# Leaky slope ahead of one exponential, split over VectorE, ScalarE and GpSimd, in the soft layer of a graph network

## The diff under test

One exponential replaces two. The leaky slope is taken ahead of it, on the scores, in the form `max(s1 + 0.8 * s2, 0.2 * s1)` or `relu(0.8 * s1 + 0.8 * s2) + 0.2 * s1`; the bias of the exponential adds `0.2 * s2` and the shift. VectorE takes the first form for the last 10 (or 11) column tiles of a step in one `scalar_tensor_tensor`. ScalarE takes the Relu of the second form for the first six column tiles, and GpSimd adds `0.2 * s1` to it in a `tensor_tensor`, 128x768. VectorE's maximum over the whole row is gone; its clip and multiply stays. `0.2 * s1` is computed once a pass. The weights have three buffers instead of two. ScalarE and VectorE each work one step ahead with their part of the scores.

```diff
--- before.py
+++ after.py
@@ -405,21 +405,28 @@
     firsts = (0, 17, 33)
     widest = max(widths) * P
     rounds = (NW - 1) // 6
+    near = 6 * P
     with ExitStack() as st:
         def sb(name, shape, dt=f32):
             return st.enter_context(nc.sbuf_tensor(f"soft_{name}", shape, dt))
 
         s1_row = sb("s1_row", [P, widest])
         counts = sb("counts", [P, 3, widest])
-        exps = sb("exps", [P, 2, 2, widest])
-        weights = sb("weights", [P, 2, widest])
+        s1_fifth = sb("s1_fifth", [P, widest])
+        above = sb("above", [P, 2, near])
+        scores = sb("scores", [P, 2, widest])
+        weights = sb("weights", [P, 3, widest])
         shift = sb("shift", [P, 2, NW])
         ps = st.enter_context(nc.psum_tensor("soft_ps", [P, 6, 512], f32))
         sem = nc.alloc_semaphore
         counts_in = [sem(f"soft_counts_in{s}") for s in range(3)]
         s1_in = [sem(f"soft_s1_in{p}") for p in range(3)]
         shifts_done = sem("soft_shifts_done")
-        larger = sem("soft_larger")
+        fifth_done = sem("soft_fifth_done")
+        above_done = sem("soft_above_done")
+        near_done = sem("soft_near_done")
+        far_done = sem("soft_far_done")
+        turn = sem("soft_turn")
         exp_done = sem("soft_exp_done")
         weighed = sem("soft_weighed")
         summed = sem("soft_summed")
@@ -443,7 +450,8 @@
                     wide = widths[p] * P
                     if p > 0:
 
-                        sp.wait_ge(exp_done, NW * p)
+                        sp.wait_ge(far_done, 2 + NW * p)
+                        sp.wait_ge(above_done, NW * p)
                     sp.dma_start(s1_row[:, 0:wide], s1_dram[firsts[p] * P:firsts[p] * P + wide].partition_broadcast(P)).then_inc(s1_in[p], 16)
                     with sp.Fori(0, rounds) as i:
                         for r in range(6):
@@ -452,22 +460,32 @@
 
             @block.vector
             def _(dve):
+                def far(p, w, n, b):
+                    wide = widths[p] * P
+
+                    dve.wait_ge(exp_done, n + 1)
+                    nc.vector.scalar_tensor_tensor(scores[:, b, near:wide], s1_row[:, near:wide], shift[:, 0, bass.ds(w, 1)],
+                                                   s1_fifth[:, near:wide], ALU.add, ALU.max).then_inc(far_done, 1)
+
                 def weigh(p, n, b, s, count):
+                    here = weights[:, b, 0:widths[p] * P]
+                    dve.wait_ge(counts_in[s], 16 * count)
+                    dve.wait_ge(exp_done, 2 + n + 1)
+                    nc.vector.scalar_tensor_tensor(here, here, 1.0, counts[:, s, 0:widths[p] * P], ALU.min, ALU.mult).then_inc(weighed, 1)
+
+                def fifth(p):
                     wide = widths[p] * P
-                    here = weights[:, b, 0:wide]
-                    dve.wait_ge(exp_done, n + 1)
-
-                    dve.wait_ge(summed, n + 1)
-                    nc.vector.tensor_tensor(here, exps[:, b, 0, 0:wide], exps[:, b, 1, 0:wide], ALU.max).then_inc(larger, 1)
-                    dve.wait_ge(counts_in[s], 16 * count)
-                    dve.wait_ge(larger, 2 + n + 1)
-                    nc.vector.scalar_tensor_tensor(here, here, 1.0, counts[:, s, 0:wide], ALU.min, ALU.mult).then_inc(weighed, 1)
+                    dve.wait_ge(s1_in[p], 16)
+
+                    dve.wait_ge(near_done, 2 + NW * p)
+                    nc.vector.tensor_scalar(s1_fifth[:, 0:wide], s1_row[:, 0:wide], 0.2, None, ALU.mult).then_inc(fifth_done, 1)
+                    dve.wait_ge(fifth_done, p + 1)
 
                 def clear(p):
                     nc.vector.memset(ps[:], 0.0).then_inc(cleared, 1)
 
                 def take(p):
-                    dve.wait_ge(summed, 2 + NW * (p + 1))
+                    dve.wait_ge(summed, 3 + NW * (p + 1))
                     full = widths[p] // 3
                     of = ps[:, 0:full, 0:3 * (D + 1)]
                     to = acc[:, firsts[p]:firsts[p] + 3 * full].rearrange("p (b n) f -> p b (n f)", n=3)
@@ -479,38 +497,68 @@
                     dve.wait_ge(taken, 2 * (p + 1))
 
                 dve.sem_inc(weighed, 3)
-                dve.sem_inc(larger, 2)
-                nc.vector.tensor_scalar(shift[:, 0], s_nodes[:, :, 1], top[:, 2:3], None, ALU.add).then_inc(shifts_done, 1)
+                dve.sem_inc(far_done, 2)
+                nc.vector.tensor_scalar(shift[:, 0], s_nodes[:, :, 1], 0.8, None, ALU.mult).then_inc(shifts_done, 1)
                 nc.vector.tensor_scalar(shift[:, 1], s_nodes[:, :, 1], 0.2, top[:, 2:3], ALU.mult, ALU.add).then_inc(shifts_done, 1)
+                dve.wait_ge(shifts_done, 2)
                 for p in range(3):
                     n0 = NW * p
                     clear(p)
+                    fifth(p)
+                    far(p, 0, n0, n0 % 2)
                     with dve.Fori(0, rounds) as i:
                         for r in range(6):
                             n = n0 + 6 * i + r
-                            weigh(p, n, (n0 + r) % 2, (p + r) % 3, 2 * i + (n0 + r) // 3 + 1)
+                            far(p, 6 * i + r + 1, n + 1, (n0 + r + 1) % 2)
+                            weigh(p, n, (n0 + r) % 3, (p + r) % 3, 2 * i + (n0 + r) // 3 + 1)
                     n = n0 + NW - 1
-                    weigh(p, n, n % 2, p % 3, n // 3 + 1)
+                    weigh(p, n, n % 3, p % 3, n // 3 + 1)
                     take(p)
+
+            @block.gpsimd
+            def _(pool):
+                def add(n, b):
+                    pool.wait_ge(above_done, n + 1)
+
+                    pool.wait_ge(exp_done, n + 1)
+                    pool.sem_inc(turn, 1)
+                    nc.gpsimd.tensor_tensor(scores[:, b, 0:near], above[:, b], s1_fifth[:, 0:near], ALU.add).then_inc(near_done, 1)
+
+                pool.sem_inc(near_done, 2)
+                for p in range(3):
+                    n0 = NW * p
+                    pool.wait_ge(fifth_done, p + 1)
+                    with pool.Fori(0, rounds) as i:
+                        for r in range(6):
+                            add(n0 + 6 * i + r, (n0 + r) % 2)
+                    add(n0 + NW - 1, (n0 + NW - 1) % 2)
 
             @block.scalar
             def _(act):
-                def both(p, w, n, b):
+                def part(w, n, b):
+
+                    act.wait_ge(near_done, n + 1)
+                    nc.scalar.activation(above[:, b], s1_row[:, 0:near], ACT.Relu, scale=0.8, bias=shift[:, 0, bass.ds(w, 1)]).then_inc(above_done, 1)
+
+                def exp(p, w, n, b, b3):
                     wide = widths[p] * P
-                    row = s1_row[:, 0:wide]
-                    at = bass.ds(w, 1)
-                    act.wait_ge(larger, n + 1)
-                    nc.scalar.activation(exps[:, b, 0, 0:wide], row, ACT.Exp, bias=shift[:, 0, at])
-                    nc.scalar.activation(exps[:, b, 1, 0:wide], row, ACT.Exp, scale=0.2, bias=shift[:, 1, at]).then_inc(exp_done, 1)
-
+                    act.wait_ge(near_done, 2 + n + 1)
+                    act.wait_ge(far_done, 2 + n + 1)
+
+                    act.wait_ge(summed, n + 1)
+                    nc.scalar.activation(weights[:, b3, 0:wide], scores[:, b, 0:wide], ACT.Exp, bias=shift[:, 1, bass.ds(w, 1)]).then_inc(exp_done, 1)
+
+                act.sem_inc(exp_done, 2)
                 act.wait_ge(shifts_done, 2)
                 for p in range(3):
                     n0 = NW * p
                     act.wait_ge(s1_in[p], 16)
+                    part(0, n0, n0 % 2)
                     with act.Fori(0, rounds) as i:
                         for r in range(6):
-                            both(p, 6 * i + r, n0 + 6 * i + r, (n0 + r) % 2)
-                    both(p, NW - 1, n0 + NW - 1, (n0 + NW - 1) % 2)
+                            part(6 * i + r + 1, n0 + 6 * i + r + 1, (n0 + r + 1) % 2)
+                            exp(p, 6 * i + r, n0 + 6 * i + r, (n0 + r) % 2, (n0 + r) % 3)
+                    exp(p, NW - 1, n0 + NW - 1, (n0 + NW - 1) % 2, (n0 + NW - 1) % 3)
 
             @block.tensor
             def _(pe):
@@ -520,14 +568,14 @@
                         ins = nc.tensor.matmul(place(m), weights[:, b, m * P:(m + 1) * P], win(wh, w), start=False, stop=False, skip_group_check=True)
                     ins.then_inc(summed, 1)
 
-                pe.sem_inc(summed, 2)
+                pe.sem_inc(summed, 3)
                 for p in range(3):
                     n0 = NW * p
                     pe.wait_ge(cleared, p + 1)
                     with pe.Fori(0, rounds) as i:
                         for r in range(6):
-                            sums(p, 6 * i + r, n0 + 6 * i + r, (n0 + r) % 2)
-                    sums(p, NW - 1, n0 + NW - 1, (n0 + NW - 1) % 2)
+                            sums(p, 6 * i + r, n0 + 6 * i + r, (n0 + r) % 3)
+                    sums(p, NW - 1, n0 + NW - 1, (n0 + NW - 1) % 3)
 
 
 class NodeSpans:
```

## The program it belongs to

```python
Wh = h @ W.T
s1 = Wh @ a1
s2 = Wh @ a2
e = jax.nn.leaky_relu(s1[rows] + s2[cols], negative_slope=NEG_SLOPE)
e = e - jnp.max(e)
exp_e = jnp.exp(e)
sum_exp = jax.ops.segment_sum(exp_e, rows, num_segments=N)
alpha = exp_e / (sum_exp[rows] + EPS)
h_prime = jax.ops.segment_sum(alpha[:, None] * Wh[cols], rows, num_segments=N)
return jax.nn.elu(h_prime)
```

## Baseline

| | us |
|---|---|
| median of 3 executions | 8758.8 |
| lowest, highest | 8752.98, 8762.77 |
| profiled execution, its own time | 8761.81 |
| its span | 8759.6 |

### Its profile

How to read it: one execution, slowest core, us unless ns; L and a number is a source line. 1 busy time by engine, 2 the same in 40 slices (tenths; PEclk the granted TensorE clock), 3 DMA queues, 4 the chain that set the end, 5 groups by cost and what they waited for, 6 DMA issues and landing times. The chain is left out here.

```text
span 8759.6 us, 191100 instructions
## 1 busy us (share of the span) xinstructions
PE 7466.4 (85%) x51209; PEld 5709.8 (65%) x51210; DVE 5960.6 (68%) x12397; ACT 4971.3 (57%) x9108; POOL 3435.0 (39%) x4082
## 2 busy tenths in 40 slices
PE   4999999978859999899999988888888888888885
PEld 3665666667759998566666655555666666666664
DVE  7888998989984445555555555555666666666666
ACT  3666666688857776444444443344555555555553
POOL 0000000000000000566666666664666666666665
PEclk8999999999989999899999987778999999999997
DMA  3333333366646664222222211112444444444444
GB/s 109 138 135 135 138 137 137 137 216 225 224 145 183 183 184 120 79 65 66 65 64 65 65 50 48 47 47 71 137 138 136 138 138 137 139 139 137 138 139 116
DMA packets 454736, 1074.63 MB, mean 123 GB/s; under 512 B 91899, under 2 KB 165036, under 8 KB 435237
## 3 DMA queue, kind: packets, MB, share of 16 engines
q1 hardware_dynamic: 325386, 755.88, 26.7%
q0 software_dynamic: 129280, 317.93, 13.2%
HBM read 848.26 MB, written 225.19 MB: 123 GB/s over the span
## 5 line engine op out<-in xcount | busy, mean ns | idle before, releaser
L2280 POOL DMA_INDIRECT att_kv_rows<-kv_dram,att_stage x1616 | 1615.5, 1000 | 867.0 <-issue 467.0
L2018 POOL DMA_INDIRECT conv_rows<-y_dram,conv_stage x1616 | 1555.4, 963 | 812.6 <-issue 409.7
L696 PE MATMUL conv_part<-conv_msgs,conv_hot 128*128 128x256 f32 x3232 | 932.6, 441 | 0.0
L875 PEld LDWEIGHTS att_mlp<-mlp_w,mlp_hid 128*128 128x128 f32 x6272 | 886.1, 225 | 9.4
L875 PE MATMUL att_mlp<-mlp_w,mlp_hid 128*128 128x128 f32 x6272 | 878.7, 308 | 0.0
L2051 PEld LDWEIGHTS conv_w_ps<-conv_w,conv_hid 100*128 100x128 f32 x3248 | 462.7, 220 | 597.9 <-DVE conv_msgs L2117 370.0
L1983 ACT ACTIVATE conv_hid<-conv_hid_ps 100x512 f32<-100x512 f32 x408 | 243.6, 597 | 1047.3 <-PE conv_hid_ps L2046 1047.3
L2103 DVE TENSOR_TENSOR conv_t<-conv_rows,conv_harm 128x384 f32<-128x384 f32 x404 | 226.1, 560 | 860.6 <-DMA conv_rows<-y_dram,conv_stage 860.3
L696 PEld LDWEIGHTS conv_part<-conv_msgs,conv_hot 128*128 128x128 f32 x3232 | 698.2, 227 | 103.9
L2051 PE MATMUL conv_w_ps<-conv_w,conv_hid 100*128 100x128 f32 x3248 | 550.6, 321 | 245.4 <-DVE conv_msgs L2117 243.0
L236 PE MATMUL count_ps<-count_cols,count_rows 128*128 128x392 bf16 x3920 | 730.1, 331 | 9.0 <-DVE count_cols L202 9.0
(11 more groups left out here) (286 smaller groups left out, 15664.9 us busy)
## 6 DMA issues: line engine op xcount, KB each, us to landing
c_dram<-count_counts SPq DMA_DIRECT2D x392, 392.0 KB, 2.4
mean_counts<-c_dram SPq DMA_DIRECT2D x343, 448.0 KB, 3.4
soft_counts<-c_dram SPq DMA_DIRECT2D x98, 1024.0 KB, 4.8
mlp_feats<-in_feats SPq DMA_DIRECT2D x405, 192.0 KB
soft_counts<-c_dram SPq DMA_DIRECT2D x49, 1088.0 KB, 5.0
w_dram<-mlp_w SPq DMA_DIRECT2D x208, 256.0 KB
att_w_rows<-w_dram SPq DMA_DIRECT2D x208, 256.0 KB, 2.8
att_lanes<-lo_dram SPq DMA_DIRECT2D x404, 128.0 KB
```

Of the source, the lines that this page charges most:

```text
L696: ins = nc.tensor.matmul(part, c.hot[:, s, t, :], rows[:, t, :], start=half == 0 and t == 0, stop=half == 1 and t == T - 1)
L875: ins = nc.tensor.matmul(self.w_ps[:, t * D:(t + 1) * D], self.hid[:, n, t * P:(t + 1) * P], self.w1[:, n, :], start=False, stop=t == T - ...
L2018: pool.indirect_dma_start(rows[:, s, t, :], None, y_dram, bass.IndirectOffsetOnAxis(ap=stage[:, s, t:t + 1], axis=0)).then_inc((gathered[s ...
L2280: pool.indirect_dma_start(kv_rows[:, s, t, :], None, kv_dram, bass.IndirectOffsetOnAxis(ap=stage[:, s, t:t + 1], axis=0)).then_inc((gather ...
```

## Forecast, written ahead of the run

VectorE was taken to bound the stage, with GpSimd's time added: 568 + 261 - 22 = 807 us, plus 20 us, 827 against 704 before. Growth of about 120 us gave 8880 us, range 8815 to 8950 us.

## On the chip

New time over old: 1.0136, so slower.

The changed kernel takes 8873.85 us (median of 6 runs, 8868.99 to 8882.94), against 8756.73 us (6 runs) for the kernel before on the same chip. The ratio is 1.0136, with a 95% interval of 1.0123 to 1.0149: slower, by about 117 us.

A forecast was written before the change was run, and what follows sets the result against it.

The forecast's parts named there:

- What bounds the stage: Soft layer's stage before the change: VectorE is the bound, two operations a step, 686 us in 147 steps, idle 18 us.
- VectorE's own work: VectorE's passes in the stage, GpSimd's time not counted, fall to 3.8 or 4.0 us a step, 568 us in all.
- GpSimd's addition: GpSimd's work in each step of the stage at 768 columns takes about 1.77 us, 261 us in all.
- Added, not overlapped: In the stage GpSimd's time adds to VectorE's, with some 0.15 us a step hidden: 568 + 261 - 22 = 807 us.
- Starts and ends: 20 us in the stage for starts, ends and three passes for a fifth of the row: 827 against 704 us.
- The other side: Stage: GpSimd's additions don't hold VectorE's; TensorE bounds at about 4.1 us a step, kernel 8660 us; chance of faster 0.12.
- The rest of the change: The third buffer of weights only removes 4 us of waiting; nothing outside the stage changes.

## Afterwards

### Why the prediction was right

The prediction was 8880 us with a range of 8815 to 8950 us; measured were 8873.85 us, slower as forecast. The main cause: in the soft layer's stage a VectorE pass that reads two tensors from SBUF and a GpSimd addition that reads SBUF do not run at the same time, so GpSimd's work is added to the engine that already bounds the stage. With VectorE's second tensor taken from PSUM instead and all else kept, the kernel took 8662 us (0.9875 of before) instead of 8874 us (1.0136 of before, on another chip), and VectorE's passes in the stage summed to 573.9 instead of 802.7 us. That kernel read 128 columns of ones in PSUM over and over in place of the counts and of `0.2 * s1`, so the place of the tensor and its repetition were not tried apart. With the addition cut from 768 columns to 8 and VectorE's tensors left in SBUF, the kernel took 8661 us (0.9871 of before): it is the length of GpSimd's work that costs the time.

The Trainium skill states in "SBUF — State Buffer", section "Who interferes with whom", that a VectorE instruction with two SBUF inputs contends with a GpSimd instruction that reads SBUF, that the shared ports are an exclusive lock, and that the order of issue decides which of the two is blocked. The runs agree: the multiply took 3.91 us beside an addition and 2.28 us alone, and an addition of 8 columns, 0.19 us at the shortest, took 2.18 us on average beside such passes. The recorded durations still overlap a little, by 0.27 us for each addition of 768 columns, so here the sum of the two was an upper bound.

Step by step:

- **What bounds the stage.** VectorE was taken as the bound, with 686 us in two passes and 18 us idle. Right: VectorE is as full after the change, and TensorE waits longer for it, 245.6 against 142.7 us.
- **VectorE's own work.** Expected 568 us. When GpSimd did not hold it, its two passes summed to 573.9 us (second tensor in PSUM) and 576.1 us (GpSimd adding 8 columns). Right to 1.5%. The new pass was put at 1.49 us (the slope used gives 1.48) and takes 1.54 us.
- **GpSimd's addition.** Scaled from 2.07 us for 896 columns to 1.77 us for 768, it measured 1.83 us on average undisturbed, 268.6 us in all instead of 261, because part of its time does not shrink with the columns (8 columns still take 0.19 us).
- **Added, not overlapped.** Expected: the sum less 0.15 us a step, 807 us. Measured: 802.7 us. The part that is hidden was sized too small: (268.6 - (802.7 - 573.9)) / 147 = 0.27 us a step. That took 18 us off the sum, while VectorE's own work was 6 us and GpSimd's additions 8 us longer than expected. That the sum is right to 4 us is in part luck: the three misses nearly cancel.
- **Starts and ends.** 20 us were added without a working, for a stage of 827 us; from 1790 us to the end of the last copy it is 825 us. The growth was called about 120 us, and 110.7 us were measured. Most of the difference comes from the other side: the stage before took 715 us by the same measure, not the 704 us that the prediction set against it. The 704 us are the two passes and the waits ahead of them alone, and leave out the clears and copies between the three passes over the columns (5.2, 6.5 and 1.0 us), while the 20 us after the change had room for them.
- **The other side.** Had nothing been held, the prediction saw 8660 us, about 100 us less than before, with TensorE as the bound at 4.1 us a step. With VectorE's second tensor in PSUM the kernel took 8662 us on a chip where before took 8774 us, 112 us less. TensorE, once a pass over the columns had started, never waited there: its only waits were at the three starts (52.7 us), and its busy time fell from 579.6 to 550.9 us. But VectorE had no gap either and went through a step of 16 tiles in 3.66 us. Both engines were full, and no run tells which of them set that pace. The 4.1 us hold only with the starts and ends counted in (598 us, from 1790 to 2388 us, in 147 steps).
- **The rest of the change.** The prediction gave the third buffer 4 us and put nothing on the single exponential. With the slope taken by VectorE for all tiles, so that only the slope ahead of a single exponential, the order of work and the third buffer were left of the change, the kernel took 0.9984 (0.9974 to 0.9993) of before. ScalarE lost half of its exponentials there; its waits for VectorE came to 94.5 us in the kernel before and to 362 us there, so this was off the path. The 12 us (10.5 us in the profile of the stage) fit a step that is 0.07 us shorter, as VectorE's neighbouring passes no longer depend on each other. The parts were not tried one by one, so this share of the account is argued and not shown.

What decided it was one pair of rows from another stage of the kernel before: the same VectorE addition at 3.00 us and at 1.08 us. The prediction read the second as VectorE's own time, rightly, but without seeing why: it met an addition of GpSimd too, only VectorE was first. VectorE's started at 8724.86 us and took 1.08 us, GpSimd's at 8724.88 us and took 2.99 us. In the first pair GpSimd's started at 8717.94 us and took 2.07 us, VectorE's at 8717.95 us and took 3.00 us. So that trace already shows the hold in both directions. Busy shares would have told the opposite story, since GpSimd was idle in the whole soft stage and VectorE's own work in it falls by 112 us.

### What to carry to other kernels

Before work is handed from VectorE to an idle GpSimd, look at what both read. If VectorE's instructions read two tensors from SBUF and GpSimd's reads SBUF, add the two times: in this kernel a tile handed over saved 0.13 us of VectorE's pass (1.05 ns a column) and cost about 0.3 us of GpSimd's addition. With the second tensor in PSUM both ran side by side, though this was tried only with 128 repeated columns of ones and not in a kernel that keeps its counts. A VectorE instruction that grows while the engine shows no idle time is the mark of this kind of wait, which no list of semaphore waits showed here.

### What the runs showed of the hardware

- The hold is not seen as idle time. In the changed kernel VectorE's idle time ahead of its passes was 11 us, and 229 us of holding lay inside its instructions' durations.
- A tiny GpSimd addition can be held for a whole VectorE pass: 8 columns took 0.19 us at best, 2.42 us at the median. VectorE, though, lost next to nothing to these short additions (576.1 us against 573.9).
- A second tensor in PSUM (128 repeated columns) did not slow VectorE: 1.54 and 2.28 us for 1,280 and 2,048 columns, as with both in SBUF (1.55 and 2.29 us).
- Recorded undisturbed, GpSimd's additions took 0.98 us for 384 columns (the shortest), 1.79 us for 768 and 2.07 us for 896, from which about 2.1 ns a column and 0.17 us of fixed time work out. VectorE took about 1.05 ns a column (2.29 us for 2,048 and 2.42 for 2,176 in the maximum of the kernel before).
